# A graph attention and expert kernel: rows normalised once while edges are counted, the input projection moved beside the maxima and the second attention, both attentions in one block over eight banks

**Trace summary.** How to read it: one execution, slowest core, us unless ns; L and a number is a source line. 1 busy time by engine, 2 the same in 40 slices (tenths; PEclk the granted TensorE clock), 3 DMA queues, 4 the chain that set the end, 5 groups by cost and what they waited for, 6 DMA issues and landing times. The chain is left out here.

```text
span 1623.9 us, 24256 instructions
## 1 busy us (share of the span) xinstructions
PE 1279.1 (79%) x7007; PEld 1139.1 (70%) x7008; DVE 950.3 (59%) x1761; ACT 489.1 (30%) x942; POOL 576.9 (36%) x470
## 2 busy tenths in 40 slices
PE   2899999126999716797777999478899999999980
PEld 1455555016999716676777899478789999999980
DVE  5677877986887479673657444224334454444445
ACT  3467767006674208422111111011111111111110
POOL 1100000000000000083000764598988772664885
PEclk9999999657999958797989999789899999999995
DMA  9034322102100010286212895767677663554558
GB/s 360 37 156 156 132 79 102 30 0 76 55 0 0 3 35 31 58 280 223 88 68 88 348 350 194 244 207 219 214 222 229 211 216 127 177 184 150 179 165 300
DMA packets 100606, 243.22 MB, mean 150 GB/s; under 512 B 11271, under 2 KB 45067, under 8 KB 99788
## 3 DMA queue, kind: packets, MB, share of 16 engines
q1 hardware_dynamic: 56268, 104.20, 20.5%
q10 hardware_dynamic: 37888, 106.97, 17.9%
q0 software_dynamic: 6400, 31.46, 5.6%
HBM read 156.81 MB, written 85.78 MB: 149 GB/s over the span
## 5 line engine op out<-in xcount | busy, mean ns | idle before, releaser
L1276 POOL TENSOR_TENSOR w_lo<-raw,w_hi 128x768 fp32r<-128x768 f32 x162 | 298.5, 1843 | 181.0 <-PE banks L1434 96.2
L1434 PE MATMUL banks<-w_hi,x_hi 128*128 (+1 forms) x828 | 298.6, 361 | 48.1 <-POOL w_lo L1276 48.1
L1434 PE MATMUL banks<-w_hi,x_lo 128*128 (+1 forms) x828 | 285.8, 345 | 0.0
L1434 PE MATMUL banks<-w_lo,x_hi 128*128 (+1 forms) x828 | 285.8, 345 | 0.0
L1564 ACT CAST x_hi<-banks 128x384 fp32r<-128x384 f32 x140 | 67.3, 481 | 688.4 <-PE banks L1421 211.2
L728 PE MATMUL ps_o<-h,weights 128*128 x1200 | 192.0, 323 | 47.9 <-DVE weights L797 42.4
L728 PEld LDWEIGHTS ps_o<-h,weights 128*128 128x128 f32 x1200 | 187.6, 201 | 52.4 <-issue 52.4
L1434 PEld LDWEIGHTS banks<-w_hi,x_hi 128*128 128x128 f32 x828 | 163.2, 197 | 49.7 <-issue 49.7
L1434 PEld LDWEIGHTS banks<-w_lo,x_hi 128*128 128x128 f32 x828 | 162.8, 197 | 0.0
L1434 PEld LDWEIGHTS banks<-w_hi,x_lo 128*128 128x128 f32 x828 | 161.9, 196 | 0.0
L1260 POOL TENSOR_SCALAR w_hi<-raw 128x768 fp32r<-128x768 f32 x162 | 143.8, 888 | 8.8 <-DMA raw<-in_sWu 8.8
(11 more groups left out here) (230 smaller groups left out, 2083.5 us busy)
## 6 DMA issues: line engine op xcount, KB each, us to landing
list_dram<-h ACTq DMA_DIRECT2D x5, 4608.0 KB, 14.7
x_row<-list_dram ACTq DMA_DIRECT2D x52, 384.0 KB, 3.6
raw<-in_gWg SPq DMA_DIRECT2D x96, 192.0 KB, 2.7
raw<-in_gWu SPq DMA_DIRECT2D x96, 192.0 KB, 3.4
raw<-in_gWd SPq DMA_DIRECT2D x48, 384.0 KB, 3.3
y_dram<-y ACTq DMA_DIRECT2D x48, 384.0 KB, 3.3
y_dram<-h ACTq DMA_DIRECT2D x5, 1536.0 KB, 18.1
shift_rows<-shift_dram SPq DMA_DIRECT2D x6, 1280.0 KB, 6.5
```

Of the source, the lines that this page charges most:

```text
L1276: nc.gpsimd.tensor_tensor(w_lo[:, b, q * D:(q + 1) * D], r, hi.bitcast(F32), ALU.subtract).then_inc(piece_cut, 1)
L1434: last = nc.tensor.matmul(ps[:, 0:I], rows[b][:, k, :], piece(buffer, w, k, which * I, I), start=(k == 0 and m == 0), stop=(k == KD - 1 an ...
```

**Timings so far.**

| | us |
|---|---|
| time, median of 3 runs (1630.61 to 1636.2) | 1633.56 |
| profiled execution, its own time | 1625.89 |
| its span in the trace | 1623.9 |
| TensorE busy over the span | 1279.1 |
| VectorE busy | 950.3 |
| GpSimd busy | 576.9 |
| ScalarE busy | 489.1 |

**Computes.**

```python
x = layernorm(x)                        # no scale, no shift
xn = layernorm(x) * g + b               # a second time, with scale and shift
def gat_conv(x, W, a_src, a_dst, bias, H, C):
    h = (x @ W).reshape(n, H, C)
    s_src, s_dst = (h * a_src).sum(-1), (h * a_dst).sum(-1)
    e = leaky_relu(s_src[src] + s_dst[dst], 0.2)
    ee = exp(e - segment_max(e, dst)[dst])
    alpha = ee / segment_sum(ee, dst)[dst]
    return segment_sum(alpha * h[src], dst).reshape(n, H * C) + bias
out1 = gat_conv(xn, W1, a_src1, a_dst1, b1, 4, 192)
out2 = gat_conv(out1, W2, a_src2, a_dst2, b2, 2, 96)
x_after = x_in + concat([x, out2]) @ Wu + bu    # Wu: (768 + 192) x 768
```

**Change tried.** Counting: the mean and variance of a row tile are taken once. ScalarE takes two roots of the same variance, of `var + eps` and of `(1 + eps) var + eps * eps`; their ratio `again` is multiplied onto the projected rows, in place of a second normalising. The one-hot buffers and their banks become a ring of four, made two groups ahead; W1 arrives in six pieces, each scaled as soon as its product with the shift is done; `counts` is cleared by GpSimd; the clearing transfers go from ScalarE's queue to SyncE's. The products with Wu leave the stage.

Attention: `attention` and `second_projection` become one block. ScalarE normalises each row tile again from the kept mean and root, TensorE turns it and multiplies it by Wu: seven tiles beside the first maxima, one around the second maxima, two inside the second attention. Shifts are found per pair of heads. The sums of the heads go round all eight banks, and ScalarE divides them. Weights cover 1250 columns and not 1280. The maxima of the second attention are taken beside the second projection. The bias b1 is brought in as `b1 @ W2`, and b2 in the network, as the bias of an existing copy. Loops over heads are written out.

```diff
+        RING = 4
+        hot_src = [sb(f"hot_src{b}", [P, CHUNK, P], BF16) for b in range(RING)]
+        hot_key = [sb(f"hot_key{b}", [P, CHUNK, KEYS], BF16) for b in range(RING)]
...
+                sp.wait_ge(pairs_ready, PER_TILE)
+                sp.dma_start(wu[:, :, :], a["Wu"][0:D, :].rearrange("(k p) n -> p k n", p=P)).then_inc(wu_in, 16)
+                sp.wait_ge(zeros_made, 1)
+                for i in range(PAIRS):
+                    sp.wait_ge(pairs_ready, (i + 2) * PER_TILE)
+                    clear("list_dram", i * LIST_CLEAR, LIST_CLEAR)
+                    clear("y_dram", i * Y_CLEAR + (TILES - PAIRS * Y_CLEAR), Y_CLEAR)
+                sp.wait_ge(lists_clear, 32 * PAIRS)
...
+                    pool.wait_ge(b_done, k + 1)
+                    nc.gpsimd.tensor_scalar(w1[:, k, :], w1[:, k, :], vector_cols[:, k:k + 1], 1.0, ALU.mult, ALU.mult)\
                         .then_inc(w1_scaled, 1)
...
+                def roots(t):
+                    act.wait_ge(var_ready, t + 1)
+                    nc.scalar.activation(std[:, 0:1], mean_var[:, t, 1:2], ACT.Sqrt, bias=eps[:, 0:1], scale=1.0)
+                    nc.scalar.activation(std[:, 1:2], mean_var[:, t, 1:2], ACT.Sqrt, bias=eps_twice[:, 0:1],
+                                         scale=1.0 + EPS).then_inc(std_ready, 1)
...
                 for t in range(T):
-                    b = t % 2
-                    if b == 0:
-                        clear("list_dram", t // 2 * LIST_CLEAR, LIST_CLEAR)
-                        clear("y_dram", t // 2 * Y_CLEAR + (TILES - PAIRS * Y_CLEAR), Y_CLEAR)
...
+                        if slot == 0 and t + 1 < T:
+                            roots(t + 1)
+                        if g + 2 < GROUPS:
+                            if g >= 2:
+                                act.wait_ge(pairs_ready, g - 1)
+                            sources(hot_src[(g + 2) % RING], g + 2, sources_ready, g + 3)
+                        if slot == 7 and t + 1 < T:
+                            take_turned(x0_t[(t + 1) % 2], t + 2)
...
+                        if g >= RING:
+                            pe.wait_ge(pairs_added, g - RING + 1)
+                        pair_products(g % RING, ps_c[:, g % RING, :]).then_inc(pairs_ready, 1)
...
+                            if slot < 2:
+                                for piece in range(3 * slot, 3 * slot + 3):
+                                    pe.wait_ge(weights_in[piece], 16)
+                                    project(b_wide, piece).then_inc(b_done, 1)
+                        if k == 0:
+                            pe.wait_ge(turned_out, t + 1)
                             if t == 0:
-                                pe.wait_ge(gb_out, 1)
-                            if t >= 1:
-                                project(ps_u, x0_t[1 - b], wu, (4, 5)).then_inc(u_ready, 1)
-                            turn(x0[b], x0_ready, t, 2 * t)
...
+                        if 0 <= k < KD:
+                            if t == 0:
+                                pe.wait_ge(w1_scaled, k + 1)
+                            last = project(x0_t[t % 2], k)
+                            if k == KD - 1:
                                 last.then_inc(h_ready, 1)
...
-                        if slot >= 6:
-                            project(ps_u, x0_t[b], wu, (slot - 4,))
-                project(ps_u, x0_t[1], wu, (4, 5)).then_inc(u_ready, 1)
+                        if slot == (KD if t >= 1 else 5) and t + 1 < T:
+                            turn(t + 1)
...
+                def measure(t):
                     for n in range(2):
...
+                        last = nc.vector.bn_stats(stats[:, n, :], acc[:, t, n * HALF:(n + 1) * HALF])
+                    last.then_inc(dve_step, 1)
                     dve.wait_ge(dve_step, step.up())
...
+                    nc.vector.bn_aggr(mean_var[:, t, :], stats[:, :, :]).then_inc(var_ready, 1)
+                def normalise(t):
+                    dve.wait_ge(std_ready, t + 1)
+                    nc.vector.reciprocal(rstd[:, t, :], std[:, :]).then_inc(dve_step, 1)
                     dve.wait_ge(dve_step, step.up())
-                    normalise(x, out).then_inc(ready, 1)
-                    dve.wait_ge(ready, 1)
+                    nc.vector.tensor_tensor(again[:, t:t + 1], std[:, 0:1], rstd[:, t, 1:2], ALU.mult)
+                    if t >= 2:
+                        dve.wait_ge(turned, t - 1)
+                    nc.vector.tensor_scalar(x0[t % 2][:, :], acc[:, t, :], mean_var[:, t, 0:1], rstd[:, t, 0:1],
+                                            ALU.subtract, ALU.mult).then_inc(x0_ready, 1)
...
+                def project_out(t):
+                    dve.wait_ge(h_ready, t + 1)
+                    nc.vector.scalar_tensor_tensor(
+                        out=h1[:, t, :].rearrange("p (n h c) -> p n h c", n=2, h=2)[:, :, :, 0:C1],
+                        in0=ps_h[:, :, 0:HALF].rearrange("p n (h c) -> p n h c", h=2), scalar=again[:, t:t + 1],
+                        in1=b_w1[:, :].rearrange("p (n h c) -> p n h c", n=2, h=2), op0=ALU.mult,
+                        op1=ALU.add).then_inc(h_out, 1)
...
+        EARLY_TILES = 7
...
+            def bank(self, h, j):
+                return (h * self.nb + j // self.per_bank) % 8
...
+        def u_bank(m):
+            if m < 2 * EARLY_TILES:
+                return 2 + m % 3
+            return 2 * (m % 2) if m < 2 * EARLY_TILES + 2 else 6 + m % 2
...
+                def normalise(t):
+                    if t >= 1:
+                        act.wait_ge(x0_turned, t)
+                    nc.scalar.activation(x0[:, :], acc[:, t, :], ACT.Identity, bias=x_shift[:, t:t + 1],
+                                         scale=x_rstd[:, t, 0:1]).then_inc(x0_ready, 1)
+                def take_x0(t):
+                    act.wait_ge(x0_turned, t + 1)
+                    if t >= 2:
+                        act.wait_ge(u_ready, 2 * (t - 1))
+                    nc.scalar.copy(out1_t[t % 2][:, 0:4, :], banks[:, u_turn_bank(t), 0:512])
+                    nc.scalar.copy(out1_t[t % 2][:, 4:KD, :], banks[:, u_turn_bank(t) + 1, 0:256]).then_inc(x0_out, 1)
...
+                def divide(L, h):
+                    act.wait_ge(L.inverse_ready, h + 1)
+                    for j in range(T):
+                        last = nc.scalar.activation(L.rows[:, j, h * L.width:(h + 1) * L.width],
+                                                    L.sums(h, j, L.width), ACT.Copy,
+                                                    scale=L.rden[h % 2][:, j:j + 1])
+                        if j % L.per_bank == L.per_bank - 1:
+                            last.then_inc(L.head_out, 1)
...
+                shifts_home(two, 0)
+                attend(two, {0: [(normalise, EARLY_TILES + 1)], 5: [(take_x0, EARLY_TILES + 1)],
...
+                def turn_x0(t):
+                    pe.wait_ge(x0_ready, t + 1)
+                    if t >= 1:
+                        pe.wait_ge(x0_out, t)
...
+                    for part in parts:
+                        n, k = part // KD, part % KD
+                        m = 2 * t + n
+                        if part == 0:
+                            pe.wait_ge(x0_out, t + 1)
+                        if k == 0 and m >= 1:
+                            pe.wait_ge(u_added, max(m - 2 if m < 2 * EARLY_TILES else m - 1, 1))
+                        last = nc.tensor.matmul(banks[:, u_bank(m), 0:HALF], out1_t[t % 2][:, k, :],
+                                                wu[:, k, n * HALF:(n + 1) * HALF], start=(k == 0), stop=(k == KD - 1))
+                        if k == KD - 1:
+                            last.then_inc(u_ready, 1)
+                def attend(L, extra):
+                    for h in range(L.heads):
+                        if h == 1:
+                            pe.wait_ge(L.shifts_out, L.pairs)
+                        for s in range(T):
+                            n = h * T + s
+                            pe.wait_ge(L.weights_ready, n + 1)
+                            for j in range(T):
+                                taken = h * L.nb + j // L.per_bank - 8
+                                if s == 0 and j % L.per_bank == 0 and taken >= 0:
+                                    pe.wait_ge(L.head_out, taken + 1)
+                                last = nc.tensor.matmul(L.sums(h, j, L.W), weights[s % RING][:, j * P:(j + 1) * P],
+                                                        L.rows[:, s, h * L.W:(h + 1) * L.W],
+                                                        start=(s == 0 and j % L.per_bank == 0), stop=(s == T - 1),
+                                                        skip_group_check=True)
+                            last.then_inc(L.weights_used, 1)
...
+                            for tile, parts in extra.get(n, ()):
+                                if parts is None:
+                                    turn_x0(tile)
+                                else:
```

(134 more changed lines are left out.)

802 lines of the change are left out of this document (371 added, 431 removed).

**Forecast.** It took TensorE to bound counting and first attention, VectorE the maxima and second attention. Terms 55 - 10 + 17 + 13 - 8 gave 67 us less, 1566 us, likely 1540 to 1594; faster 0.94.

**After the run.**

| | before | after |
|---|---|---|
| time, median (range), us | 1634.55 (1630.61 to 1636.2) | 1551.53 (1550.29 to 1554.92) |
| span of the profiled execution, us | 1623.9 | 1549.8 |

The account below looks back on a forecast made before the run.

Parts of the forecast that it names:

- a pace of 2.45 us a group: Counting loop: without 84 us of Wu products and half the normalising, TensorE, VectorE and ScalarE near 2.2 us, 2.45 with waits.
- The sum of the counting stage: Counting stage: earlier start and lighter steady loop together end it about 55 us sooner.
- The early start: Start of counting: 11.3 us clearing hold and 34.8 us bias wait leave the path; loop begins near 32, not 56 us.
- The first maxima: First maxima: seven Wu tiles, 74 us plus some 12 before, against VectorE's 73; TensorE sets the stage, 10 us longer.
- The way to slower: Clock beside the maxima stays 0.54, seven tiles take twice as long, second attention stalls more: 1645 us; slower given 0.03.
- The first attention: First attention: division on ScalarE, eight banks end the stop between heads; TensorE floor 3.35 us a step against 3.75, 17 less.
- Second projection and second maxima in one stage: Between the attentions: maxima beside the second projection, two VectorE stages becoming one, 13 us less.
- The second attention: Second attention: two Wu tiles add 18 us of TensorE on some 48; from VectorE-bound to TensorE-bound, 8 us more.

**Why the prediction was right, and where its reasons were not.**

The forecast, 1566 us (1540 to 1594) and faster, was right in direction and range; the kernel took 1551.53, 14.5 us less than forecast. The main cause is the counting loop. Without the products with Wu, with W1's products spread over six groups and the one-hot columns made two groups ahead, it takes 182.6 us for 230.6 between its fourth and its last addition, which is 48.0 of the 74.1 us between the two traces; the stage also gets going 19.7 us sooner.

**Where the loop's gain comes from: partly misread.** The prediction saw 84 us of products with Wu and half of the normalising leave a loop bound by TensorE, and let the three engines then share a pace of 2.45 us a group. The pace was right: 182.6 / 76 = 2.40. The reason was half of it. Taken out of the kernel before alone, Wu's products gave 11.6 us, the second normalising none, and both together 5.6. In the old order VectorE waits for TensorE in three groups of a tile, which carry two products with W1 each (3.26 us apart), while in most of the others TensorE waits for VectorE; with two buffers neither can run ahead. TensorE, now with stops, is granted a clock of 0.86 where it had 1.00, so that it loses part of what it was relieved of: it is busy 164 us for 590 records, where the new kernel needs 141 for 585. The prediction had TensorE's busy time shrink and kept its speed. Its pace was 2.2 us of work a group and 0.25 of waits; measured were 1.86 (TensorE), 2.02 (VectorE) and 1.93 (ScalarE) of work, so that the waits were larger.

**What does carry it is the order, once the work is gone.** What counts in it is one product with W1 in each of six groups, beside the dots that keep VectorE (a row of `h1` times the two attention vectors), and one-hot buffers filled two groups ahead. In the new kernel the loop took 188.5 us with only the buffers put back to two, 191.8 with only the products put back to two in each of three groups, 210.2 with both put back, and 182.6 with neither undone: either nearly does, and without both 27.6 us are lost (the kernel takes 1579.5 us). Of these, 17.3 us are TensorE's own busy time for as many records (158.7 against 141.4, clock 0.85 against 0.99) and the other 10.3 longer stops. From the other side, four buffers in the old order, with the Wu products and the second normalising out, took the loop from 225.0 to 203.0. The Trainium skill, "TensorE: Matmul & The Clock Gate", in the section "A second HAM failure mode: psum-queue depth-cycling", tells of frequent short stops between groups of matmuls that make the clock swing and lower the throughput. The trace with both undone agrees: records of 1.49 and 0.84 us alternate, and the granted clock is 0.85. But with neither undone TensorE stops as often (42 times in the loop, 40 us, against 37 times and 51 us) and has 0.99, so the number of stops alone doesn't explain it here.

**The removal is needed too, by a sum of rows.** The loop of after keeps TensorE busy 141.4 us; with the 84 us of Wu's products it would be some 225, an estimate, and more than the 182.6 that the loop takes. Keeping the products in the new order was not run. Elsewhere the products cost 29.0 us: that is what the kernel without any of that work gained after the counting stage.

**The sum of the counting stage was too low.** The prediction's own steps were a start 24 us sooner and 2.45 us a group for 3.03 (230.6 / 76), 44 us over 76 groups: 68 together. It wrote 55; measured were 67.5. No row asked for the cut, which made this term 12.5 us too small.

**The sum came out near in part by luck.** In the traces its terms are 7.1 us short together, 74.1 for 67: counting 12.5 and the stage of the second projection 6.8 too small, the first attention 10.7 too large, the rest 1.5. What is left of the 14.5 us comes mostly from the profiled execution of before, some 9 us under its median.

**The early start: the size about right, the cause not shown.** The forecast was 24 us sooner, measured were 19.7. The gain was laid first to ScalarE's queue, which stood 11.3 us on a clearing transfer. From the timeline of before:

```profile
28.93 1.02 DVE L459 BATCH_NORM_STATS2 stats<-acc 128x6 f32<-128x384 f32 x2 [8.09 <-DMA acc<-in_x]
33.56 1.49 PE L326 MATMUL ps_c<-hot_key,hot_src 128*128 128x400 bf16 x4 [13.59 <-ACT hot_src L275]
44.97 0.96 DVE L525 COPY b_w<-ps_h 128x768 f32<-128x768 f32 x1 [8.26 <-PE ps_h L342]
```

TensorE did wait 13.6 us for the source columns that ScalarE made behind that transfer, ready at 33.4 us. But VectorE's key columns of the same group were ready only at 31.0, since VectorE had waited 8.1 us for the rows of the second tile; so the hold by itself can account for some 2.4 us at that point, an estimate from these rows. With the transfers back on that queue the new kernel's fourth addition came 1.3 us later; the transfer then stood for 2.2 us only, so that run doesn't repeat the hold. With four buffers in the old order, the queue was held even longer, 13.4 us, and the fourth addition still came at 44.3 us and not at 54.9. The other cause that was named, scaling W1 piece by piece, fits the trace: the scaling began at 45.0 us before, behind the whole bias product, for which VectorE waited 8.3 us, and at 23.9 after. It was not run by itself. Nor was a third, which the prediction didn't name: the rows of x now come in one transfer for each tile, and Wu is loaded from 42.8 us on and not from 4.2, beside them; VectorE's wait for x is gone.

**The first maxima: right.** Forecast 10 us longer, because TensorE's seven tiles would set the stage; measured 11.3. They take 79.4 us without the moved work and 100.2 with it. The tiles, put at 74 us after 12, took 78.7 after 8.1; VectorE was through with its maxima 10.0 us before TensorE with the last tile, and waited for it. The 13.4 us from there to the first product of attention stand in no term of the forecast. The way to slower, a clock that stays at 0.54 there, did not come about: with seven tiles of products TensorE had 0.87, and 0.52 when they were left out.

**The first attention: right in sign, a third of the size.** Forecast 17 us less, measured 6.3. The forecast took 3.75 us for a step of one source tile before, which no row shows; the stage's 148.3 us over its 40 steps, with its ramp and the changes of head, are 3.71. The steady step was 3.28 us already. ScalarE makes the weights of one step (timelines of before and of after):

```profile
410.08 1.36 ACT L679 ACTIVATE weights<-shift_rows,src_low 128x1280 f32<-128x1280 f32 x1 [0.76 <-PE ps_o L728]
...
413.36 1.36 ACT L679 ACTIVATE weights<-shift_rows,src_low 128x1280 f32<-128x1280 f32 x1 [0.76 <-PE ps_o L728]
```

```profile
334.45 1.34 ACT L746 ACTIVATE weights<-shift_rows,src_low 128x1250 f32<-128x1250 f32 x1 [0.81 <-PE banks_a L850]
...
337.73 1.34 ACT L746 ACTIVATE weights<-shift_rows,src_low 128x1250 f32<-128x1250 f32 x1 [0.81 <-PE banks_a L850]
```

In both kernels the rows are 3.28 us apart and wait for TensorE, so that TensorE's floor, forecast at 3.35, was already reached before. 40 such steps are 131.2 us. So the changes of head and the ramp held 17.1 us before, about what the forecast took off, and they still hold 10.8 after. At a change of head the eight banks do remove the wait for a bank, but the divisions stand in ScalarE's order ahead of the next weights, and VectorE waits (timelines of after):

```profile
362.08 3.23 ACT L753 ACTIVATE h<-banks_a,rden 128x192 f32<-128x192 f32 x10 [2.17 <-DVE rden L1005]
```

```profile
366.56 1.52 DVE L985 SCALAR_TENSOR_TENSOR weights<-shift_rows,s_src,weights 128x1250 f32<-128x1250 f32 x1 [4.52 <-ACT weights L746]
```

**Second projection and second maxima in one stage: larger than forecast.** 19.8 us less for 13. The reason, two stages of VectorE becoming one, is in the traces: its maxima began 36.2 us into this stage and ended 64.2 us into it before, behind the projections, and began at 9.7 and ended at 45.8 after, between them. That end is 18.4 us sooner. The Wu tile in the stage costs 1.9 us; no other run took it apart.

**The second attention: right.** Forecast 8 us more, with TensorE as the limit; measured 7.1, with TensorE busy 59.0 of 61.0 us, and 6.3 come back when its Wu tiles are left out.

**Open.** With two buffers and two products in each of three groups the new kernel's loop is 14.8 us shorter than that of the old order without the same work (210.2 against 225.0). Turning a tile ahead, with its dots in the next tile, is the largest difference left between the two, but not the only one, and it was not run alone.

**What to carry to other kernels.**

When work leaves a loop's busiest engine, look at which engine ends each part of one turn: where two engines are the limit by turns, the gain is in putting the heavy work of one beside the heavy work of the other, or in buffers deep enough to level them out, and until one of these is done the removal may give little: here 11.6 us for 84 us of products. The old durations need not carry over either: here TensorE, relieved of part of its work, was granted a clock of 0.84 where it had 1.00. And a step taken from a stage's length over its count holds the ramps and the changes too: read two neighbouring rows of the steady part.

**What the runs showed of the hardware.**

- TensorE's granted clock fell when work was taken off it. In the counting loop it was 1.00 where TensorE was busy 217 of 231 us; 0.84 and 0.86 where it was busy 170 of 219 us (the kernel before without the products with Wu) and 164 of 225 (without the second normalising too); and 0.99 where it was busy 141 of 183 (the kernel after). The share of busy time doesn't tell these apart, with 78 and 73% against 77. Nor does the longest stop: 2.0 us at 0.99, 2.2 at 0.84, and 3.2 at 0.85 in the kernel after with both parts undone. What decides stays open. Of the two levels, 1.2 and 2.4 GHz, the four records that took 1.49 us for 0.84 show the lower. TensorE's waits (total us, times, longest us), of the kernel before without the products with Wu and of the kernel after:

```profile
PE ps_c L326 <- DVE hot_key L439: 46.5, 28, 2.2
...
PE ps_c L333 <- DVE hot_key L444: 26.9, 29, 2.0
```

- Two buffers for four, and W1's products two in each of three groups for one in each of six, cost 5.9 and 9.2 us alone and 27.6 together: undoing one at a time undersells both.
- The same clearing transfer of 1536 KB held ScalarE's queue for 11.3 us in the kernel before, and for 2.2 us in the kernel after with the transfers put back there. Why is not shown.
